# Causal attention with two layer norms on eight cores: pieces and scores as two 64-row tiles of TensorE per head pair, operands stacked by 0/1 matmuls

**Trace summary.** The page is one execution under the profiler, slowest core; times in us unless marked ns, Lnnn a source line. Parts: engine busy times, 40 slices in busy tenths (PEclk is TensorE's granted clock), DMA queues, the critical chain, the costliest instruction groups (busy, mean ns, idle before and its releaser), DMA issues.

```text
span 362.1 us, 5461 instructions; the slowest of 8 cores (354.6 to 362.1 us)
## 1 busy us (share of the span) xinstructions
PE 317.9 (88%) x1898; PEld 185.1 (51%) x1898; DVE 246.8 (68%) x512; ACT 186.7 (52%) x370; POOL 91.1 (25%) x122
## 2 busy tenths in 40 slices
PE   4992599408898999999999999999999999999894
PEld 1471367106454555455656554656554555565452
DVE  6101087466999988887888788887866618945755
ACT  1131205015334567775758776475878656656413
POOL 9601303121231130012432003333000323502532
PEclk9697599957999999999999999999999999999999
DMA  7699996993001014000101000100000000000001
GB/s 202 155 121 151 282 155 122 143 156 40 2 4 42 0 53 143 0 3 1 45 4 43 4 0 2 31 17 2 2 0 2 0 5 1 2 31 29 3 0 58
DMA packets 12347, 18.57 MB, mean 51 GB/s; under 512 B 1696, under 2 KB 5664, under 8 KB 12320
## 3 DMA queue, kind: packets, MB, share of 16 engines
q1 hardware_dynamic: 11808, 18.09, 25.7%
q10 hardware_dynamic: 512, 0.13, 0.2%
HBM read 8.39 MB, written 2.62 MB: 30 GB/s over the span
## 4 chain that ended last, share of the span: by engine, by line
PE 68%; DVE 14%; DMA 7%; issue 5%; SPq 2%; POOL 1%; ACT 1%; ACTq 0%; POOLq 0%; DVEq 0%
PE psum L722 19%; PE psum L693 18%; PE psum L744 17%; DMA xqT<-in_xq_t 7%; DVE tops L1017 6%; PE psum L651 4%; SPq L529 2%; PE psum L662 2%; DVE psum L1012 1%; PE psum L827 1%; PE psum L797 1%; PE psum L786 1%; PE psum L760 1%; PE psum L803 1%; DVE shifted L982 1%
## 5 line engine op out<-in xcount | busy, mean ns | idle before, releaser
L896 ACT ACTIVATE probs<-psum 128x512 f32<-128x512 f32 (+4 forms) x302 | 155.4, 557 | 87.3 <-PE psum L722 81.0
L1017 DVE TENSOR_REDUCE tops<-psum 128x2 f32<-128x1024 f32 x96 | 113.6, 1221 | 23.7 <-PE psum L693 23.4
L722 PE MATMUL psum<-q_st,k_st 128*128 128x512 f32 (+7 forms) x432 | 119.4, 351 | 0.8 <-ACT probs L896 0.5
L693 PE MATMUL psum<-k_st,q_st 126*128 126x512 f32 (+1 forms) x320 | 102.6, 408 | 6.6 <-DVE tops L1017 5.1
L722 PEld LDWEIGHTS psum<-q_st,k_st 128*128 128x128 f32 x432 | 74.0, 190 | 62.4 <-ACT probs L896 41.9
L1012 DVE CUSTOM_DVE_ANT_0 psum<-psum,edge 128x256 f32<-128x256 f32 (+1 forms) x128 | 68.0, 586 | 38.2 <-PE psum L693 37.7
L1159 POOL TENSOR_TENSOR probs<-probs,cut 128x256 uint32<-128x256 uint32 x64 | 48.5, 762 | 149.1 <-ACT probs L896 145.3
L744 PE MATMUL psum<-probs,v_st 128*17 128x512 f32 (+7 forms) x864 | 79.6, 440 | 1.1 <-POOL probs L1159 1.1
L693 PEld LDWEIGHTS psum<-k_st,q_st 126*128 126x128 f32 x320 | 55.3, 195 | 28.1 <-DVE tops L1017 10.5
L744 PEld LDWEIGHTS psum<-probs,v_st 128*17 128x17 f32 x864 | 14.4, 95 | 21.9 <-ACT probs L896 10.2
L651 PE MATMUL psum<-xqT,w_q 128*128 128x512 f32 x16 | 11.3, 843 | 13.2 <-DMA xqT<-in_xq_t 13.2
(11 more groups left out here) (79 smaller groups left out, 187.7 us busy)
## 6 DMA issues: line engine op xcount, KB each, us to landing
k_st<-parts_k SPq DMA_DIRECT2D x24, 256.0 KB, 9.6
q_st<-q_parts SPq DMA_DIRECT2D x36, 64.0 KB, 2.5
xT<-in_x_t SPq DMA_DIRECT2D x4, 512.0 KB, 12.2
q_parts<-parts_q SPq DMA_DIRECT2D x3, 512.0 KB, 9.3
xqT<-in_xq_t SPq DMA_DIRECT2D x2, 512.0 KB, 12.0
x_res<-in_x_own SPq DMA_DIRECT2D x1, 1024.0 KB, 5.8
q_st<-parts_q SPq DMA_DIRECT2D x6, 128.0 KB, 4.6
out<-result SPq DMA_DIRECT2D x3, 256.0 KB, 2.2
```

The lines of the kernel that those rows point to most:

```text
L693: last = nc.tensor.matmul(slot(item)[:, half, :keys], q_st[:TOP_ROW, n % QBUFS, p, half, at:at + P], k[:TOP_ROW, pair, kc * CH:kc * CH + k ...
L722: last = nc.tensor.matmul(slot(use)[:, 0, at * cols:(at + 1) * cols], k[:, pair, kb * P:(kb + 1) * P], q_st[:, n % QBUFS, p, half, columns ...
L896: nc.scalar.activation(probs[:, s % PROBS, h + 1 - n:h + 1, columns(s)], slot(use)[:, 0, :n * cols].rearrange("p (h q) -> p h q", h=n), AC ...
L1017: last = nc.vector.tensor_reduce(top, slot(item), AX_X, ALU.max)
```

**Starting point.**

| what | before |
|---|---|
| time, median of 3 runs | 363.42 us (363.38 to 364.04) |
| the profiled execution's own time | 363.97 us |
| its span (slowest core, core 6) | 362.1 us |
| spans of the 8 cores | 354.6 to 362.1 us |
| mean granted TensorE clock of the cores | 0.948 to 0.966 |
| TensorE busy | 317.9 us (88%) |
| VectorE busy | 246.8 us (68%) |
| ScalarE busy | 186.7 us (52%) |
| GpSimd busy | 91.1 us (25%) |
| moved by transfers | 18.57 MB |

**Task.**

```python
# x: (4, 2048, 256) f32, 16 heads of 16; y = layernorm(x + attention(x)); out = layernorm(y + linear(y))
Q, K, V = (split_heads(x @ w, 16) for w in (qw, kw, vw))
score = einsum('bhqd,bhkd->bhqk', Q, K) / sqrt(256)          # causal
attn = einsum('bhqk,bhkd->bhqd', softmax(score), V)
y = layernorm(x + merge_heads(attn) @ ow)
# linear: y and its weight are both rounded, in blocks of 32, to an FP6 grid with one scale a block
out = layernorm(y + quantised(y) @ quantised(weight).T + bias)
```

**Patch.** The two heads of a pair get 64 rows each: 48 of data (three terms of 16), two for the shift and the rest zero or one. Head 0 lies in rows 0 to 63 and head 1 in rows 64 to 127 of the same operand; each score or piece matmul names 64 (or 48) of these rows. Operands are made by TensorE: a 0/1 matrix ("pickers", written by VectorE from the identity) picks the rows of the high and low parts, and ScalarE (VectorE for the first four query picks) evacuates the bank into the operand, adding the ones in the case of keys. The transfers `stack`, `stage` and `queries` and the buffer in main memory go. Six of the twelve key and query projections, four of the eight value blocks and 22 picks stay before the first step; the rest are laid between steps 9 and 41, in the banks that scores use. The first ring has four slots of one bank in place of two of two. Four query buffers take the place of three. Scores of narrow steps share a bank in twos, not in fours. Quantising the linear weights moves from before the first step into the last chunk.

```diff
-QBUFS = 3
+QBUFS = 4
...
-    return next(n for n in (4, 2, 1) if n * width_of(s) <= CH)
+    return PAIRS if PAIRS * width_of(s) <= CH else 1
...
-SHARED = ("shift", "sums", "turn_pair")
-TIMES = {"shift": (110, 150, 0), "sums": (430, 300, 0), "turn_pair": (220, 270, 0),
+SHARED = ("shift", "sums", "turn_pair", "proj", "v", "pick")
+TIMES = {"shift": (110, 150, 0), "sums": (430, 300, 0), "turn_pair": (220, 270, 0), "proj": (1750, 1200, 0), "v": (1750, 600, 0), "pick": (470, 600, 0),
...
+    mine, ahead = pieces(0), pieces(1)
+    first = [("wake", WAKE_FIRST, 0), *keys(0, 0, 0), *asked(0, 0), *pick("k", 0, 0, 0, 0), *pick("q", 0, 0, 0, 0),
+             *keys(0, 0, 1), *mine[:2], *pick("k", 0, 0, 1, 0), *mine[2:4], *pick("q", 0, 0, 0, 1), *mine[4:6],
+             *pick("k", 0, 0, 0, 1)]
+    both = [*mine[6:], ("split", 0), *ahead[:SHIFT_AFTER], ("shift", 0), *ahead[SHIFT_AFTER:AHEAD]]
+    fill = [pick("k", 0, 0, 1, 1), *v(0), keys(0, 1, 0), asked(0, 1), keys(0, 1, 1), keys_of(0, 1, 0),
+            pick("q", 0, 1, 0, 0), keys_of(0, 1, 1), *v(1)]
+    for items in fill:
+        first += [*both[:FILL], *items]
+        del both[:FILL]
+    first += [*both, ("empty_sums",)]
+    spread = {9: pick("q", 0, 1, 0, 1), 10: asked(1, 0), 11: [*keys(1, 0, 0), *pick("q", 1, 0, 0, 0)],
+            12: keys_of(1, 0, 0), 13: keys(1, 0, 1), 14: keys_of(1, 0, 1), 16: v(2)[0], 17: pick("q", 1, 0, 0, 1), 18: v(2)[1],
+            20: v(3)[0], 22: v(3)[1], 24: asked(1, 1), 25: keys(1, 1, 0), 26: keys_of(1, 1, 0), 27: keys(1, 1, 1),
+            28: keys_of(1, 1, 1), 33: pick("q", 1, 1, 0, 0), 41: pick("q", 1, 1, 0, 1)}
...
+    width = [width_of(s) + EXTRA + LATE_WIDTH * (s in spread) for s in range(NSTEP)]
+    for s, items in spread.items():
+        beside[s][HG - 1] += items
...
-RINGS = [("proj", "v"), ("weights", "piece", "shift", "sums", "half_out", "turn_heads", "turn_deq")]
+RINGS = [("proj", "v", "pick"), ("weights", "piece", "shift", "sums", "half_out", "turn_heads", "turn_deq")]
+RING_SLOTS = (BANKS + 1, SLOTS)
...
-            def stage(t, oc, i):
-
-                sp.wait_ge(*low_made(t, oc, i, 0))
-                load(q_parts[oc, i], parts[t][:].bitcast(F32), q_stored)
-
-            def stack(t, oc, i, b):
-
-                kc = 2 * i + b
-                if b == 0:
-                    sp.wait_ge(ones_set, oc + 1)
-                for term, part in enumerate(K_TERMS):
-                    if part:
-                        sp.wait_ge(*low_made(t, oc, i, b))
-                    else:
-                        sp.wait_ge(high_ready, HIGH_NUMBER[t, oc, i, b] + 1)
-                    load(k_st[oc][term * TERM_ROWS:(term + 1) * TERM_ROWS, :, kc * CH:(kc + 1) * CH].bitcast(F32),
-                         parts[t][:, part, b * CH:(b + 1) * CH].bitcast(F32), stacked[oc][kc])
-
-            def queries(n):
-
-                g, qc = CHUNKS[n]
-                oc, at = g // (NG // IC), g % (NG // IC) * PAIRS
...
+            load(*keys_of(2), k_in[2])
+            load(*keys_of(3), k_in[3])
+            load(xqT[:, :, CH:], by_block(xq_t)[:, :, CH:], q_in[1])
+            load(cut[:], cut_d, cut_in)
+            load(bias[:, 0], fb.partition_broadcast(P), bias_in)
 
...
+            def pick(t, oc, i, b, pair):
+
+                item = ("pick", t, oc, i, b, pair)
+                once(pickers_set, 1)
+                once(*low_made(t, oc, i, b))
+                pe.wait_ge(*free_for(item))
+                for part in range(PARTS):
+                    last = nc.tensor.matmul(slot(item)[:, 0], pickers[:, "kq".index(t), part, pair],
+                                            parts[t][:, part, b * CH:(b + 1) * CH], start=part == 0, stop=part == PARTS - 1)
+                last.then_inc(made(item)[0], 1)
 
...
                 for half in range(2):
-                    last = nc.tensor.matmul(slot(item)[:, half, :keys],
-                                            q_st[:TOP_ROW, n % QBUFS, p, half, at:at + P],
-                                            k[:TOP_ROW, pair, kc * CH:kc * CH + keys], start=True, stop=True)
+                    rows = slice(half * HALF, half * HALF + DATA)
+                    last = nc.tensor.matmul(slot(item)[:, half, :keys], q_st[rows, n % QBUFS, p, at:at + P],
+                                            k[rows, pair, kc * CH:kc * CH + keys], start=True, stop=True)
...
-                last = nc.tensor.matmul(slot(use)[:, 0, at * cols:(at + 1) * cols], k[:, pair, kb * P:(kb + 1) * P],
-                                        q_st[:, n % QBUFS, p, half, columns(s)], start=True, stop=True)
-                if at == together(s) - 1:
+                rows = slice(half * HALF, (half + 1) * HALF)
+                last = nc.tensor.matmul(slot(use)[:, 0, at * cols:(at + 1) * cols], k[rows, pair, kb * P:(kb + 1) * P],
+                                        q_st[rows, n % QBUFS, p, columns(s)], start=True, stop=True)
+                if closes(s, h):
...
+            def pick(t, oc, i, b, pair):
+
+                item = ("pick", t, oc, i, b, pair)
+                if t == "k":
+                    act.wait_ge(*made(item))
+                    act.wait_ge(ones_set, 1)
+                    nc.scalar.activation(k_st[oc][:, pair, (2 * i + b) * CH:(2 * i + b + 1) * CH], slot(item)[:, 0],
+                                         ACT.Identity, bias=top_ones[:]).then_inc(freed(item)[0], 1)
+                elif turn_of(oc, i):
+                    act.wait_ge(*made(item))
+                    n = CHUNKS.index((oc * PAIRS + pair // PAIRS, i))
+                    nc.scalar.activation(q_st[:, n % QBUFS, pair % PAIRS], slot(item)[:, 0],
+                                         ACT.Copy).then_inc(freed(item)[0], 1)
+
...
-                    act.dma_start(q_st[TOP_ROW + part:TOP_ROW + part + 1, n % QBUFS].rearrange(
-                        "o p a (j q) -> o (p a j) q", q=P).bitcast(F32),
+                    act.dma_start(q_st[DATA + part::HALF, n % QBUFS].rearrange("a p n -> a (p n)").bitcast(F32),
...
+            by_pair = ident[:].rearrange("p (a d h) -> p h a d", a=2, h=OCP)
+            for t, terms in enumerate((K_TERMS, Q_TERMS)):
+                for term, part in enumerate(terms):
+                    rows = pickers[:, t, part].rearrange("p h (a r) -> p h a r", a=2)[:, :, :, term * HD:(term + 1) * HD]
+                    last = nc.vector.tensor_copy(rows, by_pair)
+            last.then_inc(pickers_set, 1)
+            nc.vector.tensor_reduce(top_ones[:], ident[:].rearrange("p (a r) -> p a r", a=2)[:, :, DATA:], AX_XY,
+                                    ALU.add).then_inc(ones_set, 1)
```

More of the change, by code:

```diff
@@ L129 @@
 BANKS = 3
-PROJ = [(t, oc, i) for i in range(2) for oc in range(IC) for t in "qk"]
 def turn_of(oc, i):
-    return i * IC + oc
+    return oc * QC + i
 def pieces(n):
@@ L175, in plan @@
     LEAD, SHIFT_LEAD = 1300, 700
[L176 to L197, removed]
+    keys = lambda oc, i, b: [("proj", "k", oc, i, b), ("low", "k", oc, i, b)]
+    asked = lambda oc, i: [("proj", "q", oc, i, 0), ("low", "q", oc, i, 0)]
+    pick = lambda t, oc, i, b, c: [("pick", t, oc, i, b, c * PAIRS + p) for p in range(PAIRS)]
@@ L234, in plan @@
     due = {n: place(CHUNK_FIRST[n]) - LEAD for n in range(1, len(CHUNKS))}
-    ready = {n: place(CHUNK_FIRST[max(0, n - QBUFS + 1)]) + (QUERIES_LEAD if n >= QBUFS else 0) for n in due}
+    needed = lambda n, i: (i[0] == "pick" and i[2] == CHUNKS[n][0] // PAIRS and i[5] // PAIRS == CHUNKS[n][0] % PAIRS and
+                           (i[3] <= CHUNKS[n][1] if i[1] == "k" else i[3] == CHUNKS[n][1]))
+    picked = {n: max([s for s, items in spread.items() if any(needed(n, i) for i in items)], default=-1) for n in due}
+    ready = {n: place(picked[n] + 1) + (QUERIES_LEAD if picked[n] >= 0 else 0) for n in due}
     spare, at = 0.0, 0
@@ L291, in plan @@
     assert at == len(queue)
+    for s in range(NSTEP):
+        if together(s) > 1:
+            moved = [item for spot in beside[s][:-1] for item in spot if item[0] in SHARED]
+            beside[s] = [[item for item in spot if item not in moved] for spot in beside[s]]
+            beside[s][-1] = moved + beside[s][-1]
     return first, beside, after
@@ L298 @@
     use for s in range(NSTEP) for h in range(HG) for use in
-    [("scores", s, h // together(s))] * ((h + 1) % together(s) == 0) + [i for i in BESIDE[s][h] if i[0] in SHARED])}
+    [("scores", s, use_of(s, h))] * closes(s, h) + [i for i in BESIDE[s][h] if i[0] in SHARED])}
 BANK = []
@@ L305 @@
     BANK.append(min(free, key=lambda bank: max([k for k, b in enumerate(BANK) if b == bank], default=-1)))
-EXPS = [BANK_USE["scores", s, HG // together(s) - 1] + 1 for s in range(NSTEP)]
-RINGS = [("proj", "v"), ("weights", "piece", "shift", "sums", "half_out", "turn_heads", "turn_deq")]
-ALL_ITEMS = [i for i in BEFORE + [i for step in BESIDE for spot in step for i in spot] + AFTER if i not in BANK_USE]
+EXPS = [BANK_USE["scores", s, uses_of(s) - 1] + 1 for s in range(NSTEP)]
```

(74 more changed lines are left out.)

237 lines of the change are left out of this document (103 added, 134 removed).

**Outcome.** Change in run time: +7.9%.

The kernel after took 392.41 us (median of 4 runs, 390.29 to 395.03) against 363.73 us of the one before, measured beside it: a ratio of 1.0786, 95% interval 1.0698 to 1.0874. It is slower on every core.

A forecast was written before the change was run, and what follows sets the result against it. Waits on memory and the kernel's own queue bound it until the first step at 83.8 us, TensorE from there. Sum: 363.4 - 32 - 21 = 310, plus 4 us for starved exponentials: 314 us; range 300 to 336 us.

The forecast's parts named there:

- The first step starts 32 us earlier: Ahead of the first step: without stacking transfers and gated loads it starts near 52 us instead of 83.8, 32 us gained.
- Added between steps are 17 us of projections and values and 12 us of picks: Between steps, on TensorE: ten projections and value blocks add 17 us and 26 picks 12 us.
- the forecast's prices: On TensorE: 1.7 us per projection or value block, 10 us for 22 picks, 0.25 us per score or piece matmul.
- Row tiles run at once: In scores and pieces: a pair's two heads, on different array rows and banks, can run at once; no row showed it.
- Halved, 66 us at best, of which I expect 50: About 270 full-width score matmuls and 255 later pieces, halved, save at best 66 us; 50 expected, as pairs wait for banks.
- a full step would then be bound by its four exponentials: In a full step after the change: four exponentials, 2.48 us, and not TensorE set the bound, which limits the gain.
- The rival of the forecast: Row tiles don't overlap, 29 us of moved work is added, exponentials stall: about 366 us; slower by over 0.2%: chance 0.06.

**Why the prediction was wrong.**

The forecast was 314 us, 49 us faster; measured was 392.4 us, 29 us slower. Main cause: the overlap of the two heads was worth some 13 us and not the 50 that were forecast, and the new layout of the work, with projections and picks between the steps, made the steps 48 us longer and not 29, which ate the whole of the 32 us earlier start. On top of that, with row tiles TensorE ran at 1.2 GHz for 58 to 82 us of the step stretch (the time from the first score to the last weighted sum; 4 to 8 us of it before), by estimate 21 us of cost. A step below is the weighted sums of one block of 128 keys, counted from 0 to 107. Pieces are the matmuls from which VectorE finds each query's largest score. Point by point:

- "The first step starts 32 us earlier." Right in size: the first score came 26 us and the first weighted sum 32 us earlier. But it was read as a saving, and it is mostly work put off: besides projections and picks, 8 of the 22 piece matmuls between the first score and the first weighted sum moved to later steps. With the key and value work put back ahead of the first step, the first score came at 88.2 us, where transfers had it at 79.1 us.
- "Added between steps are 17 us of projections and values and 12 us of picks." Mis-sized. With two full-row matmuls in place of the tiles, and the weighted sums of narrow steps moved behind the fourth score, the steps were nearly all at full clock and still 48 us longer than before. Steps 8 to 28 hold most of it: 51.1 us before, 88.9 after, 93.3 in that kernel. By the forecast's prices the nine projections and value blocks and 20 picks that lie there are 25 us. What the forecast left out is that the schedule also moved pieces there: 96 piece matmuls after, 72 before, 6 us more at its 0.25 us each. Some 7 us of the 37.8 stay open, part of which may be the 7 to 14 us of low clock in that stretch. The four key projections, 16 key picks and four value blocks (21 us by its prices) left out took 24 us off that stretch, but 24 piece matmuls went from it as well and the whole kernel gained 7 us, so that run does not confirm the prices one by one. In the stretch 104 to 128 us of core 4, after, VectorE stood still for 12.7 us for want of pieces, while TensorE made picks (L648), a projection (L624) and a value block. That is read from the trace and wasn't tested by itself (L838 evacuates picks, L890 are exponentials, L704 scores, L677 pieces):

```profile
107.84 2.32 PE L648 MATMUL psum<-parts_k,pickers 128*128 128x512 f32 x8
...
108.68 2.43 ACT L838 ACTIVATE k_st<-psum,top_ones 128x512 fp32r<-128x512 f32 x4
...
111.92 1.98 PE L624 MATMUL psum<-xT,w_k 128*128 128x512 f32 x4
112.02 0.87 ACT L890 ACTIVATE probs<-psum 128x384 f32<-128x384 f32 x2 [0.91 <-PE psum L704]
...
125.07 0.43 DVE L1012 CUSTOM_DVE_ANT_0 psum<-psum,edge 128x256 f32<-128x256 f32 x1 [12.72 <-PE psum L677]
```

- "Row tiles run at once": right. Two pieces of 512 columns cover 0.50 us, where two full-row ones had covered 0.64 us, and a full step fell from 3.05 to 2.60 us. Before (core 6) and after (core 4):

```profile
206.92 0.64 PE L693 MATMUL psum<-k_st,q_st 126*128 126x512 f32 x2
...
110.09 0.50 PE L677 MATMUL psum<-k_st,q_st 48*128 48x512 f32 x2
```

  The Trainium skill says the same of the mechanism: in "TensorEngine Tiling (Array Packing)", section "Tiling Modes", different tiles can load weights and multiply in parallel.
- "Halved, 66 us at best, of which I expect 50": the step that failed most. It was worked out on TensorE's columns alone, although the same paragraph said that a full step would then be bound by its four exponentials. It gave them 2.48 us, and that row holds waits between them, too short to be marked; the step just ahead of it, before, has all four in 2.06 us:

```profile
204.53 2.06 ACT L896 ACTIVATE probs<-psum 128x512 f32<-128x512 f32 x4 [0.56 <-PE psum L722]
```

  With the wait for the first score that stands ahead of them in both kernels (0.5 us) a full step can't be shorter than some 2.6 us in this order of work, so it could give 0.45 us of its 3.05, and it gave that. Only 31 of the 108 steps are full ones: 14 us. In the 28 steps of the last chunk, of 256 columns or fewer, nothing came at all (42.3 us before, 43.3 after). With the weighted sums behind the scores in both, the kernels of 128 rows and of 64 rows differ by 9.7 us in steps 28 to 107, where most cores of both have full clock, and by 3.5 us in steps 8 to 28: 13 us. In the latter the one with tiles has 13.7 us of low clock and the other 3 to 7, so that tiles at full clock would give a little more. The Trainium skill's "TensorEngine Tiling (Array Packing)" has this too, in "PSUM Bottleneck": tiling speeds up TensorE and not the evacuation of its banks. By that rule the trace agrees, as ScalarE's four exponentials (2.07 us) and one wait of 0.50 us fill the 2.60 us.
- The clock had no term in the sum. On the two cores with 58 us of low clock in the step stretch this stretch took 306 to 307 us, on the five with 78 to 82 us it took 312 to 314 us, and on the one with 75 us 310 us: some 0.31 us lost for each at 1.2 GHz. The mean of 73 us after, against 6 before, is 21 us, an estimate that stretches this rate over the whole of the low clock. In the kernel with fillers, steps 56 to 80 took 62.5 us on cores without low clock and 84.7 us on the one with 54 us of it, which is 0.41; by that rate the cost would be 27 us. That the tiles bring it on is shown from two sides. With 128 rows for each score and piece, and all else as after, the clock was 0.97 to 1.00 and the kernel 9 us faster (383.3 us), about what 21 us of clock less 13 us of overlap give. Filler matmuls of 128 rows brought the low clock down from 58 to 82 us to 27 to 38 us on seven of eight cores, though at their own cost (401.5 us). Most falls lie in or just behind narrow steps (of 256 columns or fewer), where TensorE waits for exponentials; with the key and value items left out, and tiles kept, the low clock was longer still (72 to 130 us), so the tiles are not all that sets it. The Trainium skill, "TensorE: Matmul & The Clock Gate", section "The HAM clock gate", describes a clock whose default is the low one and which activity of the array releases; the runs with 128 rows and with fillers agree in direction.
- Something not looked at was the order of work in narrow steps. Two heads of a pair go to two banks, and both banks fill only with heads 3 and 4, behind the weighted sums of another step; ScalarE then idles 1.0 to 1.2 us a step. Moving the weighted sums behind the fourth score gave 12 us (380.0 us), part of it through a better clock (34 to 58 us of low clock); with 128 rows, where the clock was already high, it gave 6 us (383.3 and 377.5 us).
- The rival of the forecast (366 us) had row tiles that don't overlap and stalls at the banks. They do overlap; the slower end came by other ways, and further off.

The terms add up in the medians of the cores: 32 us earlier; 48 us for the layout of the change without tiles at near full clock (the three step stretches of the kernel with 128 rows and sums behind, against before); 21 us for the clock; 6 us for the order in narrow steps; 13 us back for the overlap. That is 30, where the median span rose by 27. With tiles undone and the order mended the change would still have been slower (377.5 us). What the forecast's prices leave of the 48 us of the layout, some 19 us, isn't explained in full: of the 42 us in steps 8 to 28 of that kernel, 26 more piece matmuls are 6 or 7 us, and a kernel that keeps the pieces where they were and moves only projections and picks wasn't tried.

**What to carry to other kernels.**

Price a TensorE saving by what ends each step once it is made, stretch by stretch: here exponentials and the wait ahead of them ended the wide steps and a wait for scores the narrow ones, and 66 us of array time were worth 13. When matmuls are made to overlap, read the granted clock of thin stretches first, because an engine that shows 96% busy (19.15 of 20 us) can be running at half speed: here the kernel with more for TensorE to do (383.3 us) beat the one with less (392.4 us). Work that is moved out of the way of the start is gained only if it lands where the limiting engine has room; put it back ahead as a test, and the price of the new way shows beside the old. And count what else the schedule moved: leaving work out changed where the pieces went, so that one stretch lost 24 us and the kernel 7.

**What the runs showed of the hardware.**

The granted clock stood at 0.5 for up to 20 us on end (72 to 92 us on core 4) while the records of TensorE covered 19.15 of 20 us. Two cores of one die with the same program spanned 388.3 and 377.0 us in one execution, at clocks 0.887 and 0.912. A microsecond at half clock cost 0.31 us over the whole step stretch and 0.41 us in steps 56 to 80 of the kernel with fillers, and not 0.5; that other engines end part of the waits would explain it and isn't shown. Two matmuls of 512 columns on two tiles of rows in two banks covered 0.50 us together, and four 0/1 picks of two passes each 2.32 us.
